# Gate, position bias and the first head's search woven into the end of the memory stage

### What does this kernel compute?

```python
# layer 0: recurrent memory (two 64x64 fast weights, one 64 vector), then experts as a gate
x  = x + attn0(layernorm(x)) * silu(ffn0(layernorm(x)))
# layer 1: 16 heads of width 8 over 2048 positions, with a relative-position bias
xn = layernorm(x)
q, k, v = xn @ Wq.T + bq, xn @ Wk.T + bk, xn @ Wv.T + bv      # reshaped to 16 heads, (2048, 8)
att = softmax(q k^T)                                          # no scale
out = (att + rel_bias[bucket(i - j)]) @ v                     # the bias acts on v alone
blk = layer_normalize(out @ Wo.T + bo + xn)
ff  = layer_normalize((blk @ W1.T + b1) @ W2.T + b2 + blk)
# the gate: ternary weights, each input divided by its root mean square
h = gelu(ternary_linear(xn, w_up));  g = silu(ternary_linear(h, w_down))
y = x + ff * g
```

### Which lines change?

The second stage is gone. Its gate, bias and search work become pieces of the memory stage's list. The sixteen entries at the end of that list (five steps of the last group's chain, with three output pieces of the group before, and eleven output pieces of the last group) each get two or three gate pieces and one bias piece of groups 0 to 2. Behind them come the gate pieces and bias pieces of group 3, with two search steps after each, and then the search steps that are left. A search step is now 1,024 columns in one pair of PSUM banks, and the same pair is used by all 32. The gate uses one PSUM bank where it used several. Buffers are shared to make room, the first two heads' loads start when the last expert product is done, the rows of ones in `kb` come from DRAM instead of a memset, and some pieces inside the four groups' levels change places.

```diff
+PEAKS = 2 * NC
+GATES = ("mean", "unit1", "turn", "up0", "up1", "up2", "up3", "square", "sum", "down", "gate")
+
+def tail_order():
+    chain = []
+    for k in range(5):
+        chain += [[(f"out{8+k}", NG - 2)] if k < 3 else [], [("chain", NG - 1, 1, k)]]
+    chain = [a + b for a, b in zip(chain[::2], chain[1::2])] + [[(f"out{k}", NG - 1)] for k in range(11)]
+    gates = [("gates", g, n) for g in range(NG) for n in range(len(GATES))]
+    biases = [piece for g in range(NG) for piece in [("pad", g)] + [("bias", g, i) for i in range(GT)]]
+    peaks = [("peak", n) for n in range(PEAKS)]
+    order = [("tail",)]
+    for n, pieces in enumerate(chain):
+        order += pieces
+        left = max(len(gates) - len(GATES), 0)
+        for _ in range(min(2 if n % 8 else 3, left)):
+            order.append(gates.pop(0))
+        if len(biases) > GT + 1:
+            order.append(biases.pop(0))
+    while gates or biases or peaks:
+        for left in (gates, biases, peaks, peaks):
+            if left:
+                order.append(left.pop(0))
+    return order
...
-    for k in range(5):
-        if k < 3:
-            order.append((f"out{8+k}", NG - 2))
-        order.append(("chain", NG - 1, 1, k))
-    order += [(f"out{k}", NG - 1) for k in range(11)]
-    return order
+    return order + tail_order()
...
+    GATE, BIAS, PEAK = banks[0], banks[6], ps[:, 2:4, :]
+    LASTS = (pe_m, f"lev{NG-1}.{GT-1}.{LEVELS-1}"), (dve_m, f"x{NG-1}.1.{LEVELS-1}"), (act_m, f"lv{NG-1}.{GT-1}.{LEVELS-2}"), (pool_m, f"aq{NG-1}.1")
...
+        sp.wait_ge(*pe_m.at(f"down{NG-1}"))
+        load_rows(sp, keep, 0, 0, False, peak_loaded)
...
+        sp.wait_ge(*pe_m.at(f"kd{NG-1}.{GT-1}"))
+        sp.wait_ge(*dve_m.at(f"w{NG-1}.{GT-1}"))
...
+        load_rows(sp, keep, 0, 0, True, keep["qk_loaded"][0])
+        for twin in (False, True):
+            load_rows(sp, keep, 1, 1, twin, keep["qk_loaded"][1])
+        store_parts(3)
...
+            if piece[:2] == "up":
+                k = int(piece[2:])
+                if k == 0:
+                    pe.wait_ge(*dve_m.at(f"xqT{g}"))
+                else:
+                    pe.wait_ge(*act_m.at(f"up{k-1}{g}"))
+                mm(GATE[:], wu[:, k, :], xqT[:], start=True, stop=True).then_inc(*pe_m.ends(f"up{k}{g}"))
...
+        def peak(n):
+            f, pair = divmod(n, 2)
+            if n == 0:
+                pe.wait_ge(peak_loaded, ROW_LOADS[False])
+            else:
+                pe.wait_ge(*dve_m.at(f"pk{n-1}"))
+            for half_ in range(2):
+                k0 = pair * 1024 + half_ * 512
+                ins = mm(PEAK[:, half_, :], keep["qb"][0][0:ROWS, f * P:(f + 1) * P], keep["kb"][0][0:ROWS, k0:k0 + 512], start=True, stop=True)
+            ins.then_inc(*pe_m.ends(f"pk{n}"))
...
+            dve.wait_ge(*pe_m.at(f"pk{n}"))
+            v.tensor_reduce(keep["mxp"][:, 0, f, pair:pair + 1], PEAK.rearrange("p a t -> p (a t)"), AX.X, ALU.max).then_inc(*dve_m.ends(f"pk{n}"))
...
-def gate_and_bias_phase(nc, ctx, sb, sem, banks, c, keep):
...
-                for n in range(ND):
-                    if n % 4 == 2:
-                        k = n // 4
-                        ib, kb_ = divmod(i * QB + k - 2, QB)
-                        pe.wait_ge(dve_s.sem, dve_s.now(f"mx{ib}.{kb_}", g) if ib >= 0 else dve_s.before(f"mx{GT-1}.{kb_}", g))
-                        mm(b[6 + k % 2][:], keep["qb"][0][0:ROWS, bass.ds(g * GW + i * P, P)], keep["kb"][0][0:ROWS, k * 512:(k + 1) * 512],
-                           start=True, stop=True).then_inc(*pe_s.ends(f"mx{i}.{k}"))
```

More of the change, by code:

```diff
@@ L139, in memory_and_ffn_phase, with early @@
     TILES = [(0, 1), (2, 3)]
+    banks = [ps[:, i, :] for i in range(8)]
+    bias, mask = keep["bias"], keep["mask"]
+    solve = ExitStack()
+    def early(name, shape, dt):
+        return solve.enter_context(nc.sbuf_tensor(name, shape, dt, side="right"))
+    w1e = early("w1e", [P, EPG, FF], F32)
+    w3e = early("w3e", [P, EPG, FF], F32)
+    w2e = early("w2e", [P, EPG, len(FCH), D], F32)
+    np_ = early("np_", [P, GT, 2, 2, P], F32)
+    xs = early("xs", [P, GT, 2, 2, 2, DS], F32)
+    kd2 = early("kd", [P, 2, GT, 2, DS], F32)
     stats0 = sb("stats0", [P, GT, 6], F32)
@@ L215, in memory_and_ffn_phase @@
+    wsum = early("w_sum", [P, 2], F32)
+    thr = early("thr", [P, 2, 2], F32)
+    pw = early("pw", [P, 2, P + 1], F32)
+    toep = early("toep", [P, 2, P], F32)
+    scratch = early("scratch", [P, P], F32)
     zero = sb("zero", [P, 6 * P], BF16)
+    one = sb("one", [3 * NC, P], BF16)
     wu, wd = keep["wu"], keep["wd"]
-    flat = srcc[:].rearrange("p t s d -> p (t s d)")
-    wpos, wneg = flat[:, 0:F2], flat[:, F2:2 * F2]
+    wpos, wneg = qkf[:, 0, :], qkf[:, 1, :]
+    solve.close()
+    heads = [{name: whole.enter_context(nc.sbuf_tensor(f"{name}{j}", [P, T], BF16, side="right")) for name in ("qb", "kb", "qs", "ks")} for j in range(2)]
@@ new lines, in memory_and_ffn_phase, with late @@
+    for name in ("qb", "kb", "qs", "ks"):
+        keep[name] = [heads[j][name] for j in range(2)]
+    def late(name, shape, dt):
+        return ctx.enter_context(nc.sbuf_tensor(name, shape, dt, side="right"))
+    tm = late("tm", [P, 2, NM, DH], F32)
+    vpad = late("vpad", [P, GT, P + 2 * (FAR - 1)], F32)
+    ppad = late("ppad", [P, GT, P + FAR], F32)
+    spad = late("spad", [P, GT, P + FAR], F32)
+    xsq = late("xsq", [P, GT, D], F32)
+    ssx = late("ssx", [P, GT], F32)
+    rmx = late("rmx", [P, GT], F32)
@@ new lines, in bias_product @@
+        def bias_product(g, i):
+            out = BIAS[:, i * P:(i + 1) * P]
+            pe.wait_ge(*pool_m.at(f"tm{g}.{i}"))
+            if i == 0:
+                pe.wait_ge(*dve_m.at(f"suf{g}"))
+                if g:
+                    pe.wait_ge(*act_m.at(f"bvT{g-1}"))
+            for n in range(ND):
+                dist = n - FAR
+                if dist == -FAR:
+                    vals = spad[:, i, FAR - 1:FAR - 1 + P]
+                elif dist == FAR:
+                    vals = ppad[:, i, 0:P]
+                else:
+                    vals = vpad[:, i, FAR - 1 - dist:FAR - 1 - dist + P]
+                ins = mm(out, tm[:, i % 2, n * NC:(n + 1) * NC, :].rearrange("p c d -> p (c d)"), vals, start=(n == 0), stop=(n == ND - 1))
+            ins.then_inc(*pe_m.ends(f"bias{g}.{i}"))
@@ L608, in _ @@
                 output(int(piece[3:]), *at)
-            elif piece != "loads":
+            elif piece == "gates":
+                gates(*at)
+            elif piece == "bias":
+                bias_product(*at)
+            elif piece == "peak":
+                peak(*at)
+            elif piece == "tail":
+                for marks, name in LASTS:
+                    if marks is not pe_m:
+                        pe.wait_ge(*marks.at(name))
+                pe.wait_ge(*act_m.at(f"g{NG-1}"))
+            elif piece not in ("loads", "pad"):
                 project(piece, *at)
@@ L701, in setup @@
                     own("minus1")
+                own(f"u{g}")
                 dve.wait_ge(*pe_m.at(f"gp{g}.{pair}"))
@@ new lines, in pad @@
+        def pad(g):
+            dve.wait_ge(*act_m.at(f"vT1{g}"))
+            if g:
+                dve.wait_ge(*pe_m.at(f"bias{g-1}.{GT-1}"))
+            v.tensor_copy(vpad[:, :, FAR - 1:FAR - 1 + P], keep["vT"][:, g * GW:(g + 1) * GW].rearrange("p (t f) -> p t f", t=GT)).then_inc(*dve_m.ends(f"pad{g}"))
+            own(f"pad{g}")
+            for i in R4:
+                ins = v.tensor_tensor_scan(ppad[:, i, FAR:], c["ones"][:], vpad[:, i, FAR - 1:FAR - 1 + P], 0.0, ALU.mult, ALU.add)
+            ins.then_inc(*dve_m.ends(f"scan{g}"))
+            own(f"scan{g}")
+            for i in R4:
+                ins = v.tensor_scalar(spad[:, i, 0:P], ppad[:, i, FAR:], -1.0, ppad[:, i, FAR + P - 1:FAR + P], ALU.mult, ALU.add)
+            ins.then_inc(*dve_m.ends(f"suf{g}"))
@@ L865, in _ @@
                 output(int(piece[3:]), *at)
-            else:
+            elif piece == "gates":
+                gates(*at)
+            elif piece == "pad":
+                pad(*at)
+            elif piece == "peak":
+                peak(*at)
+            elif piece == "tail":
+                for marks, name in LASTS:
+                    dve.wait_ge(*marks.at(name))
+                dve.wait_ge(*pool_m.at(f"c2{NG-1}"))
+                v.memset(vpad[:], 0.0)
+                v.memset(ppad[:], 0.0)
+                v.memset(spad[:], 0.0).then_inc(*dve_m.ends("cleared"))
+                own("cleared")
+            elif piece != "bias":
                 project(piece, *at)
@@ L887, in project @@
                     act.wait_ge(*dve_m.at(f"nb{g-2}"))
[L888 removed]
+                a(nuT2[g % 2][:], PB[0:DS, :], ACT.Identity, bias=w["nmb2"][:]).then_inc(*act_m.ends(f"nu{g}"))
             if piece == "path":
@@ L976, in _ @@
                 project(piece, *at)
+            elif piece == "gates":
+                gates(*at)
+            elif piece == "bias" and at[1] == GT - 1:
```

(10 more changed lines are left out.)

512 lines of the change are left out of this document (226 added, 286 removed).

### What does the profiler show before the change?

How to read it: one execution, slowest core, us unless ns; L and a number is a source line. 1 busy time by engine, 2 the same in 40 slices (tenths; PEclk the granted TensorE clock), 3 DMA queues, 4 the chain that set the end, 5 groups by cost and what they waited for, 6 DMA issues and landing times. The chain is left out here.

```text
span 1412.2 us, 23886 instructions
## 1 busy us (share of the span) xinstructions
PE 1209.1 (86%) x7228; PEld 582.6 (41%) x7228; DVE 948.9 (67%) x1375; ACT 714.3 (51%) x1338; POOL 200.2 (14%) x264
## 2 busy tenths in 40 slices
PE   3889979798327888799999899999999999999943
PEld 2778867687217777322222222222222222222232
DVE  3533545444443555688888788887888878888845
ACT  2333433332011111277777777777777767777710
POOL 3130211310152333200000000000000000000032
PEclk7899989898558888799999999999999999999975
DMA  4030001010135000003111111111102110211001
GB/s 110 10 79 11 21 11 44 1 23 1 23 44 43 0 0 0 20 15 33 34 22 14 34 33 22 13 33 36 21 15 33 34 25 12 33 34 22 13 4 30
DMA packets 114768, 35.45 MB, mean 25 GB/s; under 512 B 101235, under 2 KB 114467, under 8 KB 114646
## 3 DMA queue, kind: packets, MB, share of 16 engines
q1 hardware_dynamic: 114646, 33.93, 13.5%
HBM read 29.09 MB, written 4.81 MB: 24 GB/s over the span
## 5 line engine op out<-in xcount | busy, mean ns | idle before, releaser
L1352 DVE TENSOR_REDUCE mxp<-ps 128x1 f32<-128x1024 f32 x524 | 623.2, 1221 | 119.0 <-PE ps L1234 118.8
L1335 ACT ACTIVATE prob<-ps 128x512 f32<-128x512 f32 x1024 | 533.0, 605 | 177.6 <-PE ps L1244 177.5
L1244 PE MATMUL ps<-qb,kb 75*128 75x512 bf16 x1027 | 319.9, 388 | 7.4 <-ACT prob L1335 3.9
L1283 PE MATMUL ps<-prob,vh 128*32 128x512 f32 x2048 | 274.3, 608 | 0.0
L1232 PE MATMUL ps<-kb,qb 64*128 64x512 bf16 x524 | 205.2, 392 | 24.2 <-DVE mxp L1352 16.9
L1234 PE MATMUL ps<-ks,qs 64*128 64x512 bf16 x524 | 205.2, 392 | 0.0
L1232 PEld LDWEIGHTS ps<-kb,qb 64*128 64x128 bf16 x524 | 48.4, 92 | 337.0 <-issue 244.0
L1244 PEld LDWEIGHTS ps<-qb,kb 75*128 75x128 bf16 x1027 | 76.0, 97 | 160.6 <-ACT prob L1335 74.7
L910 ACT COPY lv<-ps 128x512 f32<-128x512 f32 (+1 forms) x96 | 52.8, 550 | 107.1 <-PE ps L460 107.0
L1422 POOL CAST nms<-nmT 16x128 bf16<-16x128 f32 x17 | 4.8, 283 | 706.6 <-DVE nmT L1358 706.6
L719 DVE TENSOR_TENSOR xs<-ps,xs 128x512 f32<-128x512 f32 x48 | 33.0, 687 | 68.4 <-PE ps L460 68.1
(11 more groups left out here) (270 smaller groups left out, 1258.5 us busy)
## 6 DMA issues: line engine op xcount, KB each, us to landing
qb<-qk_parts SPq DMA_DIRECT2D x162, 32.0 KB
kb<-qk_parts SPq DMA_DIRECT2D x162, 32.0 KB
qs<-qk_parts SPq DMA_DIRECT2D x144, 32.0 KB
ks<-qk_parts SPq DMA_DIRECT2D x144, 32.0 KB
qk_parts<-qkparts SPq DMA_DIRECT2D x16, 192.0 KB, 2.4
bias<-rel_table SPq DMA_DIRECT2D x16, 120.0 KB
w1e<-in_ffn_w SPq DMA_DIRECT2D x8, 176.0 KB, 2.7
w3e<-in_ffn_w SPq DMA_DIRECT2D x8, 176.0 KB, 2.7
```

The costliest lines, as they stand in the source:

```text
L1244: return mm(ps[:, EB + (j * NU + u) % ER, :], kb[j][0:KR, kt * P:(kt + 1) * P], qb[j][0:KR, q0:q0 + 512], start=True, stop=True)
L1283: ins = mm(ps[32 * n:32 * n + VW, OB, :], vh[:, j, kt, :], prob[:, v % RING, n, :], start=(v % HV == 0), stop=(v % HV == HV - 1))
L1335: nc.scalar.activation(prob[:, u // QUAD % RING, u % QUAD, :], ps[:, EB + (j * NU + u) % ER, :], ACT.Exp).then_inc(*act_s.ends(f"e{j}.{u}"))
L1352: return v.tensor_reduce(mxp[:, h % 2, f, pair:pair + 1], ps[:, bank:bank + 2, :].rearrange("p a t -> p (a t)"), AX.X, ALU.max)
```

### How long did it take before?

| what | value |
|---|---|
| median of 3 runs | 1412.1 us (1411.68 to 1420.85) |
| profiled execution | 1414.2 us, span 1412.2 us |
| busy share PE, DVE, ACT, POOL | 86%, 67%, 51%, 14% |
| 350 to 375 us: PE busy, granted clock | 10.32 of 25 us, 0.59 |
| 375 to 400 us | 10.43 of 25 us, 0.57 |
| 400 to 425 us | 6.10 of 25 us, 0.54 |
| 475 to 500 us | 23.59 of 25 us, 0.93 |
| 550 to 575 us | 25.00 of 25 us, 0.86 |

### What happened to the run time?

The kernel now needs 1.3% more time.

| what | before | after |
|---|---|---|
| median | 1411.9 us (1411.68 to 1420.85, 4 runs) | 1431.4 us (1427.98 to 1437.0, 4 runs) |
| ratio, 95% interval | | 1.013 (1.008 to 1.018) |
| profiled execution, span | 1414.2 us, span 1412.2 us | 1428.0 us, span 1426.2 us |
| busy share PE, DVE, ACT, POOL | 86%, 67%, 51%, 14% | 85%, 67%, 50%, 14% |

The kernel became about 1.3% slower. Two instructions that exist in both programs cut the span into parts that can be compared: the last `xs` of the recurrence's solve, and the first reduction of the search maxima into `nmx`, with which the attention begins. In the new kernel the middle part falls in two: the woven part, up to the start of the search at 472 us, and the end part behind it.

What follows compares the result with a forecast made beforehand. TensorE's work set a floor of 150 us in the 230 us stretch; in-order waits and search steps added idle time. 346 + 136 + 80 = 562 us against 576 us, a gain of 14 us: likeliest 1397 us, range 1374 to 1419 us.

Steps and rivals of the forecast that it cites:

- the last group's chain starts at 346 us, and the change acts from there on: Before the attention: the change acts on 230 us, from about 346 us to the old second stage's end at 576 us.
- sixteen woven entries at 8.5 us each, 136 us: Last group's chain and outputs with gate and bias pieces: 6.5 us of TensorE each, about 8.5 us with in-order waits.
- The prediction's own strongest other case: Last group's serial chain: GpSimd stretches VectorE, 10.5 us an entry, 168 us, kernel about 1430 us; slower by over 1% 0.12.
- the end part, group 3's gate and bias and 32 search steps, takes 80 us: After the chain: search steps of about 1.9 us, only about half their time covered by other matmuls; 80 us in all.
- the attention behind costs what it did: Attention, from 576 us in the old kernel: its cost should stay unchanged.
- idle slots of the tail, filled by the work of three groups: Tail up to 432.6 us, TensorE mostly idle: gate and bias products of three groups fill the idle slots; no separate size.

### Why was the prediction wrong?

The forecast was 1397 us, in a range of 1374 to 1419 us, with faster as the likeliest case; 1431.4 us was measured, 1.3% slower than before.

**The main cause, outright.** The stretch from the end of the solve to the attention, which was to become cheaper by weaving, became at least 28 us longer (234.6 to 262.6 us in the two profiles; 263 to 268 us in the four kernels with one bank pair and whole matrices, 226 us in the three experiments that kept the old stage). That ate the whole 28 us which the new order inside the levels gives. The order alone, put into the old kernel, made it 1385.0 us, ratio 0.979 (0.975 to 0.982). What makes it long are two things, each shown by its removal from a kernel of 1431.8 us that differed from the changed one only in the order of its loads. The first is the search's single pair of PSUM banks (with two pairs 1402.3 us, 29.5 us less, all of it behind the first search maximum). This is new in the changed kernel: the old one alternated between two banks. The second is GpSimd's matrix building beside the last group's chain (with all but two matrices cut to one column 1406.3 us, 25.5 us less, nearly all of it ahead of the first search maximum). The old kernel built these matrices too, and how much of their price the weaving added isn't shown. Either of them taken away makes the changed kernel slightly faster than the old one (ratios 0.991 and 0.994, both clear of 1). Both at once weren't tried. The attention is a second, smaller cause: 14.5 us in the two profiles, 6 to 12 us between the other kernels of either structure.

In the forecast's own terms the two profiles differ from it by these amounts: the start of the chain 29 us earlier, the woven entries about 21 us longer, the end part 23 us longer, and the attention 14.5 us longer.

**The step: the last group's chain starts at 346 us, and the change acts from there on.** It failed by a term that was left out. The diff also moved pieces inside the levels, and the sum gave this nothing. The end of the solve came 28.5 us earlier. The same order alone in the old kernel ended the solve 27.9 us earlier. It was the largest gain of the change, and with it the sum, otherwise as it stood, would have been lower still, at about 1368 us: the terms below were mis-sized by more than the final miss shows.

**The step: sixteen woven entries at 8.5 us each, 136 us.** The mechanism was named, the size was off: some 157 us, from 315 to 472 us, 9.8 us an entry. TensorE's own work was sized well, 6.5 us an entry against 109 us busy in all, 6.8 us an entry. The estimate allowed 2 us an entry for in-order waits, and it was 3 us. The trace shows how long such a wait is when a matrix of 3.5 us begins just before an operation of VectorE: 3.88 us instead of 0.69 us for the gate's scaling, and 8.40 us of idle TensorE behind it. The prediction's own strongest other case, GpSimd stretching VectorE inside the serial chain at 10.5 us an entry and some 1430 us in all, names this mechanism. The run with short matrices shows that it holds in the changed kernel (25.5 us), and not that it is worse there than before. That the other case's total was met is luck: the woven part came out 11 us shorter than its 168 us and the chain began 29 us earlier, while the end part was 23 us and the attention 14.5 us longer, and these errors nearly cancel.

**The step: the end part, group 3's gate and bias and 32 search steps, takes 80 us.** Too small: it took 103 us (472.1 to 575.6 us). The step was put at 1.9 us, with 1.22 us for the reduction and 0.7 us for matmul and hand-over. The reduction was right (1.22 us). But in the last 25 us, with only search steps left, TensorE is busy less than half of the time, the granted clock was 0.50 there (1.2 GHz), the pair of matmuls took 1.03 us instead of 0.60 us, and a step took 2.35 us. The second step's matmuls also waited 14.9 us for the first reduction, behind a queue of VectorE work of which four operations beside two matrices took 7.38 us (0.88 us where they ran alone). So the step's price alone, 2.35 us instead of 1.9 us, explains at most 14 us over 32 steps; the rest lies in waits that were taken to be covered by other work, the 14.9 us among them. With two bank pairs a step took 1.17 us at a clock of 0.65: the matmul no longer stands in the ring, so its speed hardly matters.

**The step: the attention behind costs what it did.** It failed: 850.2 us against 835.7 us, though it does the same work (2048 products with `vh` and 1024 exponentials in both). At each of the three turns of its loop (the jumps back to its start) ScalarE stayed away 5.6 to 6.1 us, against 2.1 to 2.3 us, and TensorE, back at about the same moment as before (782.1 and 782.2 us), had to wait 3.2 us for ScalarE's result. In the 5 us behind the turn its granted clock was 0.50 (785 to 790 us), where it had been 1.00, and a whole turn, from the first table load to the second, took 193.3 us instead of 187.6 us (189 to 190 us in the three experiments that kept the old structure). The three pauses together are 11.4 us longer (17.8 against 6.5 us); how much of the attention's loss they cause isn't shown by these two profiles. What it is not has been shown: the new order of loads in the old kernel left its time alone (ratio 0.999) and the old order in the new kernel too (1431.8 us); buffers on multiples of 64 bytes gave 1431.4 us; nine more ScalarE instructions in the old kernel gave 1412.5 us and gaps of 2.1 to 2.2 us. What bears on it: 119 ScalarE instructions that do nothing, ahead of the loop of the kernel with two bank pairs, shortened the gaps from 4.7 to 7.2 us to 2.3 to 2.8 us, 9.3 us in all, the attention by 4.5 us and the kernel by 5.5 us (one profile of each, in different rounds). So what stands in ScalarE's stream ahead of the loop has a part in it, perhaps by the place of the loop's code. The traces also hold packets of two DMA queues of the kind `instruction`: five start in each long pause of the changed kernel, two in each short one of the kernel before. They don't say for which engine, and the longer pause alone may catch more of them. Why the stream matters, and where the rest of the loss goes, stays open; the other engines' code, moved in the same way, wasn't tried.

**The step: idle slots of the tail, filled by the work of three groups.** This held in itself. The gaps of TensorE between the last chain's pieces did take up the gate and bias products: from 313 to 472 us it was busy 109 us, against 93 us before. It gains little, because from 472 to 576 us the old stage, with all its fillers (independent work put between the steps of a chain) in one place, kept TensorE busy 93 of 104 us with a clock of 0.87, and the new one, which had used its fillers up, kept it busy 58 of 104 us with 0.68. Work was moved from a place where it covered the search to one where it covered the chain.

### What carries over to other kernels?

A filler can be spent once. Before moving work into the gaps of one serial part, ask which other serial part it was hiding; here it was the search for maxima, 32 steps that needed either fillers or a second pair of banks. And where a matmul feeds a reduction over one buffer, the step is the sum of both at the lower clock (2.35 us), with two buffers only the longer of them (1.17 us): that one change turned 1431.8 into 1402.3 us.

Keep long GpSimd operations over SBUF away from a serial chain of VectorE: here a gate scaling of 0.69 us took 3.88 us beside one, and TensorE stood 8.40 us. Read a part of the span from more than one profile before a few us of it carry an argument: the old kernel's middle stretch was 234.6 us in one profile and 226 us in three of its variants. And time the parts of a bundled change one by one: the reordering that looked like housekeeping alone gave 1385.0 us, better than any kernel here that held the main idea.

### What did the runs show of the hardware that was not expected?

- The share of time in which the DMA engines are busy says little by itself. For the same bytes (17.10 MB) the order of the loads alone took it from 14.9% to 27.2%, at a time ratio of 0.999 (0.998 to 1.001); shifting buffers by 32 bytes took it from 19.3% to 16.0% (1431.8 and 1431.4 us).
- An engine's pause at the turn of a loop isn't a constant. ScalarE's was 2.1 to 2.8 us in some programs and 4.5 to 7.2 us in others with the same loop body, and 119 instructions that do nothing, put ahead of the loop, moved it from the second range to the first in one program.
- A pause of one engine can be followed by a low clock on another. In the changed kernel TensorE was busy 0.73 us of the 5 us from 780 us on, and in the next 5 us its granted clock was 0.50; the kernel before was busy 2.79 us there and stayed at 1.00. What that costs isn't shown: pauses shorter by 9.3 us in all made the attention only 4.5 us shorter.
- VectorE operations that take one SBUF input were held by GpSimd as hard as those with two: four `spad` operations, 0.88 us in a row where they ran alone, lasted 7.38 us beside two matrices of 3.5 us.
